# The last pair's stores move into the final stage, and the weighing units follow the samples they read

### What does this kernel compute?

```python
def _L1_conv_ref(x, W_ref, b_ref, W_ws, b_ws):
    off = conv(x, W_ref) + b_ref                       # offsets of 4 places per channel
    offs = concatenate([off, zeros, 2.0 * center - off], axis=-2)   # 9 places
    coords = offs + base
    samp = _grid_sample_zeros(x, coords[..., 0], coords[..., 1])
    scr = samp.transpose(3, 4, 0, 1, 2).reshape(B, Hh, Ww, Cc, KE)  # a plain reshape of (c, k, b, y, x)
    out = jnp.einsum('bhwck,ck->bhwc', scr, W_ws) + b_ws
    return out.transpose(0, 3, 1, 2) + x
def _L2_conv_ref(x, w1, b1, w2, b2):                   # L3 is the same with its own weights
    return conv(relu(conv(x, w1) + b1), w2) + b2 + x
x = _L0_conv_ref(x, ...); x = _L1_conv_ref(x, ...); x = _L2_conv_ref(x, ...); x = _L3_conv_ref(x, ...)
```

### What was edited?

The last pair's stores are issued in the last stage, half of them by SyncE and half by GpSimd's queue. The units are sorted by the last pair that they read, and start at turn 10 instead of 17; 22 lie in the loop and 10 in the last stage (5 of image 2 and 5 of image 3). The inputs of these 10 have buffers of their own, and those that need no sample of the last pair are loaded at the end of the loop's stage. The wait for the cleared pads moves from the start of the last stage to layers 1 and up.

```diff
+def last_pair_of(u):
+    each = UNIT * 128 * TERMS // PIX
+    return max(n // (PLACES * BATCH) * (BATCH // PAIR) + n % BATCH // PAIR for n in range(u * each, (u + 1) * each))
+def unit_order():
+    return sorted(range(OWN * (SIDE // 8)), key=last_pair_of)
+def first_unit_at():
+    return last_pair_of(unit_order()[0]) + 2
+def weighed_late():
+    return unit_order()[OWN_CH * (BATCH // PAIR) - first_unit_at():]
...
         def unit_of(q):
-            return q - DELAY if q >= DELAY else None
+            return q - FIRST_AT if q >= FIRST_AT else None
...
             pairs(sp, body)
-            store(PAIRS - 1)
-            samples_written(PAIRS)
+            for n, u in enumerate(weighed_late()):
+                sp.dma_start(last_of.x_in[:, n].rearrange("p r w -> p (r w)"), unit_lines(residual, u)).then_inc(last_of.x_loaded, 16)
+            samples_written(PAIRS - 1)
+            for n, u in enumerate(weighed_late()):
+                if last_pair_of(u) < PAIRS - 1:
+                    sp.dma_start(last_of.taken[:, n], unit_samples(samples, u)).then_inc(last_of.taken_loaded[n], 16)
...
-        UNITS_AFTER = [[FIRST]] + [[u for u in (FIRST + 2 * c - 1, FIRST + 2 * c) if u < LAST] for c in range(1, len(CONVS))]
+        UNITS_AFTER = {1: [0], 3: [1, 2], 4: [3, 4, 5], 5: [6, 7, 8], 6: [9]}
+        UNITS_AFTER = [UNITS_AFTER.get(k, []) for k in range(len(CONVS))]
...
         @block.sync
         def _(sp):
-            for u in range(FIRST, LAST):
-                s, i = u % SLOTS, u // UNITS
-                since(sp, unit_done, u - SLOTS - FIRST + 1)
-                sp.dma_start(taken[s][:], flat[u]).then_inc(taken_loaded[s], 16)
...
+            b, c = images(LAST_PAIR)
+            sp.dma_start(samples[c, FIELD, b, :].rearrange("b (h w) -> h b w", w=SIDE), last_of.centre_v[:]).then_inc(rest_stored, 16)
+            for r in range(GROUP):
+                for s in range(2):
+                    sp.dma_start(half_fields(samples, b, c, r, 0)[s], lanes(last_of.value_off, r, s)).then_inc(off_stored, 16)
+            sp.wait_ge(off_stored, LAST_PAIR * OFF + OFF // 2)
+            sp.wait_ge(sym_stored, OFF // 2)
+            for m in range(FIELD):
+                sp.dma_start(samples[c, m, b, 0:SIDE],
+                             last_of.value[m * QUARTER + USED:m * QUARTER + USED + PAIR, 0:SIDE]).then_inc(rest_stored, 16)
+            sp.wait_ge(rest_stored, (LAST_PAIR + 1) * REST)
+            for n, u in enumerate(LATE):
+                if last_pair_of(u) == LAST_PAIR:
+                    sp.dma_start(taken[:, n], unit_samples(samples, u)).then_inc(taken_loaded[n], 16)
...
         @block.gpsimd
         def _(pool):
+            b, c = images(LAST_PAIR)
+            for r in range(GROUP):
+                for s in range(2):
+                    pool.dma_start(half_fields(samples, b, c, r, FIELD + 1)[s], lanes(last_of.value_sym, r, s)).then_inc(sym_stored, 16)
+            for n in range(len(LATE)):
+                pool.wait_ge(taken_loaded[n], 16)
...
         @block.tensor
         def _(pe):
-            pe.wait_ge(pads_zero, 4)
...
                 if layer:
                     wait_finished(pe, layer - 1, i)
+                    pe.wait_ge(pads_zero, 4)
                 else:
-                    since(pe, unit_done, (i + 1) * UNITS - FIRST)
+                    since(pe, unit_done, units_of(i))
...
             for k, (layer, i) in enumerate(CONVS):
-                if k:
-                    for u in UNITS_AFTER[k + 1] if k + 1 < len(CONVS) else []:
-                        sum_unit(u)
                 if layer % 2:
                     add_inputs(k)
-                if k:
-                    for u in UNITS_AFTER[k]:
-                        finish_unit(u)
+                for n in UNITS_AFTER[k]:
+                    finish_unit(n)
+                for n in UNITS_AFTER[k + 1] if k + 1 < len(CONVS) else []:
+                    sum_unit(n)
```

More of the change, by code:

```diff
@@ L1450, in images, with __init__, sb, half_fields @@
     return slice(q % in_channel * PAIR, (q % in_channel + 1) * PAIR), q // in_channel
-def weighed_early():
-    per_channel = BATCH // PAIR
-    return OWN_CH * per_channel - (per_channel + 1)
+def last_pair_of(u):
[7 more added lines that the diff above has]
+    return unit_order()[OWN_CH * (BATCH // PAIR) - first_unit_at():]
+class Last:
+    def __init__(self, nc, ctx):
+        def sb(n, shape):
+            return ctx.enter_context(nc.sbuf_tensor(f"last_{n}", shape, F32))
+        sem = semaphores(nc, ctx, "last")
+        FULL, late = nc.NUM_PARTITIONS, len(weighed_late())
+        self.centre_v = sb("centre_v", [SIDE, PAIR, SIDE])
+        self.value, self.value_off, self.value_sym = (sb(n, [FULL, COLS]) for n in ("value", "value_off", "value_sym"))
+        self.taken = sb("taken", [FULL, late, UNIT, TERMS])
+        self.x_in = sb("x_in", [UNIT * CH, late, 2, PAD])
+        self.off_stored, self.rest_stored, self.x_loaded = sem("off_stored"), sem("rest_stored"), sem("x_loaded")
+        self.taken_loaded = [sem(f"taken_loaded{n}") for n in range(late)]
+REST = 16 * (1 + FIELD)
+OFF = 16 * 4 * GROUP
+def half_fields(samples, b, c, r, first):
+    return samples[c, first:first + FIELD, b.start + r // 2, :].rearrange(
+        "m (k h s e x) -> s e m k h x", h=2, s=2, e=2, x=COLS // 2)[:, r % 2]
+def lanes(t, r, s):
+    at = r * QUARTER + 8 * s
+    return t[at:at + 8, :].rearrange("p (h x) -> p h x", h=2)
+def unit_samples(samples, u):
+    flat = samples.rearrange("c k b x -> (c k b x)").rearrange("(u t p k) -> u p t k", t=UNIT, p=128, k=TERMS)
+    return flat[u]
+def unit_lines(residual, u):
+    units = SIDE // 8
+    return residual[u // units * CH:(u // units + 1) * CH, u % units * 8:(u % units + 1) * 8, :].rearrange(
+        "c (t r) w -> t c (r w)", r=2)
 class Ready:
@@ L1531, with sample_and_weigh @@
 PICK_SCALE = -1.0 / ONE
-def sample_and_weigh(nc, own, residual, planes, signs, samples, ready):
+def sample_and_weigh(nc, own, residual, planes, signs, samples, ready, last_of):
     with ExitStack() as ctx:
@@ L1578, in sample_and_weigh @@
         UNITS = SIDE // UNIT_ROWS
-        DELAY = IN_C + 1
-        assert UNITS * OWN == PAIRS
+        ORDER, FIRST_AT = unit_order(), first_unit_at()
+        assert all(last_pair_of(ORDER[n]) <= FIRST_AT + n - 2 for n in range(PAIRS - FIRST_AT))
         UNIT_P = UNIT * CH
@@ L1589, in sample_and_weigh @@
         centre_u = sb("centre_u", [SIDE, PAIR, SIDE])
[L1590 to L1593, removed]
+        centre_v, value, value_off, value_sym = last_of.centre_v, last_of.value, last_of.value_off, last_of.value_sym
         taken = [sb(f"taken{s}", [FULL, UNIT, TERMS]) for s in range(2)]
@@ L1609, in sample_and_weigh @@
         LAY_AT = 2
-        off_stored, rest_stored = sem("off_stored"), sem("rest_stored")
-        REST = 16 * (1 + FIELD)
+        off_stored, rest_stored = last_of.off_stored, last_of.rest_stored
         SPLITS = 3
         SIDES = 2 * GROUP
-        OFF = 16 * 2 * SIDES
         taken_loaded = [sem(f"taken_loaded{s}") for s in range(2)]
@@ L1679, in store @@
                     for r in range(GROUP):
-                        fields = samples[c, first:first + FIELD, b.start + r // 2, :].rearrange(
-                            "m (k h s e x) -> s e m k h x", h=2, s=2, e=2, x=HALF)
                         for s in range(2):
-                            lane = r * QUARTER + 8 * s
-                            sp.dma_start(fields[s, r % 2], t[lane:lane + 8, :].rearrange("p (h x) -> p h x", h=2)
-                                         ).then_inc(off_stored, 16)
+                            sp.dma_start(half_fields(samples, b, c, r, first)[s], lanes(t, r, s)).then_inc(off_stored, 16)
                 sp.wait_ge(off_stored, (q + 1) * OFF)
@@ L1689, in store, with load_unit @@
                                  value[m * QUARTER + USED:m * QUARTER + USED + PAIR, 0:SIDE]).then_inc(rest_stored, 16)
-            flat = samples.rearrange("c k b x -> (c k b x)").rearrange("(u t p k) -> u p t k", t=UNIT, p=FULL, k=TERMS)
             def samples_written(n):
                 sp.wait_ge(rest_stored, n * REST)
[L1697 to L1701, removed]
+            def load_unit(n, s):
+                sp.dma_start(taken[s][:], unit_samples(samples, ORDER[n])).then_inc(taken_loaded[s], 16)
+                sp.dma_start(x_in[s][:].rearrange("p r w -> p (r w)"), unit_lines(residual, ORDER[n])).then_inc(x_loaded[s], 16)
             def body(q, slot, before, after, unit):
@@ L1712, in body @@
                     samples_written(q - 1)
-                    load_unit(unit, 1 - slot)
+                    load_unit(unit, unit % 2)
                 if after:
@@ L1944, in sum_terms @@
                     if u:
-                        dve.wait_ge(line_done, lines_by((u + DELAY - 1) * STEPS + CENTRE_AT))
+                        dve.wait_ge(line_done, lines_by((u + FIRST_AT - 1) * STEPS + CENTRE_AT))
```

(78 more changed lines are left out.)

### Where does the old version spend its time?

How to read it: one execution, slowest core, us unless ns; L and a number is a source line. 1 busy time by engine, 2 the same in 40 slices (tenths; PEclk the granted TensorE clock), 3 DMA queues, 4 the chain that set the end, 5 groups by cost and what they waited for, 6 DMA issues and landing times. The chain is left out here.

```text
span 2742.9 us, 53125 instructions; the slowest of 8 cores (2692.5 to 2742.9 us)
## 1 busy us (share of the span) xinstructions
PE 2493.4 (91%) x20484; PEld 1323.2 (48%) x20484; DVE 1637.6 (60%) x2588; ACT 1450.0 (53%) x1782; POOL 905.6 (33%) x1248
## 2 busy tenths in 40 slices
PE   1888889999999969889968499999999999999969
PEld 0333348888888848677832133333333333333322
DVE  7143316666655656555645466666666777777742
ACT  2243432222212223333313599999999999999920
POOL 1111111100001100000033466666666666666631
PEclk9999999999999989999989699999999999999989
DMA  7898870222211468999569221111111111111121
GB/s 214 261 302 275 296 217 13 54 46 43 44 39 39 135 151 236 220 256 258 166 145 300 91 38 26 26 26 27 26 25 31 36 35 35 35 36 36 32 64 42
DMA packets 234994, 300.20 MB, mean 109 GB/s; under 512 B 113732, under 2 KB 183512, under 8 KB 215768
## 3 DMA queue, kind: packets, MB, share of 16 engines
q1 hardware_dynamic: 202968, 251.54, 32.6%
q10 hardware_dynamic: 25600, 23.55, 3.2%
q0 software_dynamic: 6176, 21.72, 3.0%
HBM read 249.05 MB, written 46.68 MB: 108 GB/s over the span
## 5 line engine op out<-in xcount | busy, mean ns | idle before, releaser
L1862 ACT ACTIVATE smp_away<-smp_t 128x1024 int32<-128x1024 f32 (+1 forms) x1056 | 1008.2, 1012 | 64.1 <-PE smp_t L1771 44.8
L1873 DVE SCALAR_TENSOR_TENSOR smp_picked<-smp_away,smp_line 128x512 f32<-128x512 int32 x1024 | 657.7, 683 | 320.6 <-PE smp_line L1805 314.3
L1972 POOL TENSOR_SCALAR smp_near<-smp_away 128x512 f32<-128x512 int32 (+1 forms) x1056 | 672.2, 639 | 392.3 <-ACT smp_away L1862 372.0
L1805 PE MATMUL smp_line<-smp_near,ready_image 64*64 64x512 f32 (+1 forms) x4352 | 546.6, 576 | 1.6 <-DVE smp_picked L1873 0.5
L1767 PE MATMUL smp_t<-ready_coords,ready_spread 64*64 64x512 bf16 x2048 | 406.3, 390 | 39.8 <-PEq L37 38.1
L1771 PE MATMUL smp_t<-ready_coords,ready_spread 64*64 64x512 bf16 x2048 | 402.2, 390 | 0.0
L1826 PE MATMUL smp_value_ps<-smp_picked,ready_fold 128*32 128x256 f32 x4096 | 327.2, 391 | 0.8 <-DVE smp_picked L1873 0.8
L671 PE MATMUL att_proj<-feats_coarse,att_w_coarse 128*128 128x512 f32 x768 | 306.0, 398 | 8.3 <-DMA att_bias_rows<-in_conv_w_b_dram 8.3
L673 PE MATMUL att_proj<-feats_fine,att_w_coarse 128*128 128x512 f32 x768 | 300.2, 391 | 0.0
L672 PE MATMUL att_proj<-feats_coarse,att_w_fine 128*128 128x512 f32 x768 | 299.7, 390 | 0.0
L1767 PEld LDWEIGHTS smp_t<-ready_coords,ready_spread 64*64 64x64 bf16 x2048 | 112.9, 105 | 378.4 <-issue 185.3
(11 more groups left out here) (214 smaller groups left out, 2793.4 us busy)
## 6 DMA issues: line engine op xcount, KB each, us to landing
fr_slots<-in_Wv_w_dram SPq DMA_DIRECT2D x64, 1024.0 KB, 7.6
late_rows<-in_Wout_w_dram SPq DMA_DIRECT2D x64, 1024.0 KB, 8.7
planes<-off_out ACTq DMA_DIRECT2D x8, 1536.0 KB
ready_coords<-planes SPq DMA_DIRECT2D x256, 48.0 KB
attended<-exp_lines ACTq DMA_DIRECT2D x32, 264.0 KB, 14.6
off_x_in<-attended SPq DMA_DIRECT2D x16, 528.0 KB
w_ring<-in_pool_pixels_dram SPq DMA_DIRECT2D x16, 512.0 KB, 5.2
fr_x<-in_tokens_dram POOLq DMA_DIRECT2D x16, 512.0 KB, 9.3
```

The costliest lines, as they stand in the source:

```text
L1805: last = pe.matmul(line[half * SIDE:(half + 1) * SIDE, 0:n], image[slot][i * SIDE:(i + 1) * SIDE, :], rhs, start=True, stop=True)
L1862: act.activation(away[step % AWAY_RING][:, :, 0:n], t_ps[s][:, :, 0:n], ACT.Abs, scale=ONE).then_inc(away_done, 1)
L1873: dve.scalar_tensor_tensor(to, by, ONE, line, ALU.subtract, ALU.mult).then_inc(picked_done, 1)
L1972: pool.tensor_scalar(near[w % X_RING][:, 0:n], away[step % AWAY_RING][:, 0, 0:n], -1.0 / ONE, 1.0, ALU.mult, ALU.add).then_inc(weight_done, 1)
```

### How fast was the old version?

| what | value |
|---|---|
| time, median of 3 runs | 2737.48 us (2735.57 to 2942.56) |
| profiled execution: time, span | 2744.64 us, 2742.9 us |
| spans of the 8 cores | 2692.5 to 2742.9 us |
| TensorE, VectorE, ScalarE, GpSimd busy | 91%, 60%, 53%, 33% |
| 2400 to 2450 us (loop): TensorE, VectorE, ScalarE, GpSimd busy | 49.97, 36.04, 46.85, 32.29 us of 50 |
| granted TensorE clock, 2600:2620, 2620:2640, 2640:2660, 2660:2680 | 1.00, 0.76, 0.73, 1.00 |
| first DMA issue of the last stage | 2643.78 us |
| a load of one unit's samples in the last stage, median to landing | 3.8 us |
| 16 issues by GpSimd in a row, early in the program | 7.73 us |

### What was expected?

The prediction took TensorE to bound the sampling loop and to wait on the last pair's stores in the tail. Its terms, 14 + 2.5 + 1.5 = 18 us saved, gave 2720 us, range 2712 to 2732.

### Faster or slower?

Faster: a run takes 0.65% less time than it did.

The kernel got faster: 2740.04 us before, 2723.42 us after (medians of 7 runs each), ratio 0.9935 with a 95% interval of 0.9912 to 0.9957. That is 17.8 us by the ratio, 16.6 us by the medians. The profiled execution has a span of 2721.2 us; its slowest core is core 6.

A forecast was written before the change was run, and what follows sets the result against it.

The forecast's parts named there:

- first convolution earlier against the last centre copy: Start of last stage: without the stores in its path the first convolution starts at 2631.3 us, 14 us earlier, loop growth included.
- loop longer by seven units: Sampling loop: seven more units, each turning one 128x128 block in 0.33 us on TensorE, add 2.3 us.
- first convolution shorter: Last stage: with a pause of some 5 us instead of 19, 2 to 3 us of lower-clock loss comes back.
- fewer units, no gap later in the stage: Last stage: seven fewer units and a 1.5 us gap ahead of the images' second half give 1 to 2 us.
- The stage change: Between the last split and the first convolution: about 0.7 us, as between the stores' landing and the first load before.
- The term for the clock: First convolution: a pause of some 5 us instead of 19 gives back 2 to 3 us lost to lower granted clock.
- The stores beside the convolutions: Last stage: stores landed near 2641 us, loads near 2645, late terms weighed near 2648, needed by 2653; about 4 us spare.
- The feared way to a slower kernel: Last stage: stores land 15 us later, or GpSimd's issuing delays its products; convolutions wait, only loop growth stays: 2740 us.

### Why was the prediction right, and where a term was off?

**Main cause.** The kernel got faster, with a ratio of 0.9935, because the last pair's stores no longer stand between the sampling loop and the first convolution. Before, TensorE waited 19.2 us there while SyncE issued 21 stores and their landing was awaited; after, 3.4 us. With the stores put back and all else as changed, the kernel took as long as before (ratio 0.9994 [0.9969, 1.0019], pause 17.7 to 18.0 us). With the stores moved and the units in the order of their number, it had the whole gain (0.9936 [0.9901, 0.9970], against 0.9935 [0.9912, 0.9957] with both parts). In every kernel tried with the stores moved, the inputs of the late units were loaded early into buffers of their own; whether the gain comes without that is not shown.

The forecast of 2720 us (2712 to 2732) rested on a sum of 18 us. Below, the loop is the time from the first to the last copy of the centre samples, one copy in each turn; the tail runs from the last of these copies to the last output copy. Term by term, as means over the eight cores:

| step | forecast, us | measured, us |
|---|---|---|
| first convolution earlier against the last centre copy | 16.3 | 15.7 (23.96 to 8.28) |
| loop longer by seven units | -2.3 | -2.5 (1040.9 to 1043.4) |
| first convolution shorter | 2 to 3, as clock | 1.5 (8.79 to 7.33) |
| fewer units, no gap later in the stage | 1 to 2 | 1.8 (84.75 to 82.94) |
| sum | 18 | 16.5 |

The times differ by 17.8 us by the ratio (its interval gives 11.8 to 24.1) and by 16.6 us by the medians, so these stretches account for the difference within its noise. Of the 15.7 us of the first step, 14.5 go with the stores: with them put back the first convolution started 22.75 us after the last centre copy (mean), against 8.28 us. The other 1.2 us (23.96 to 22.75) go with the clearing of the pads, which now runs beside the first convolution; that part was not undone by itself.

**The stage change and the loop were right.** The forecast allowed 0.7 us from the last split to the first convolution; it took 1.2. That the loop would grow by the transposes alone was right too: TensorE bounds it, and 7 x 0.33 = 2.3 us against 2.5 measured. The 16.3 in the table is the forecast's 14 us plus this 2.3.

**The term for the clock was mis-sized, and its reason explains only a third of what came.** The forecast said that a pause of some 5 us instead of 19 would give back 2 to 3 us of the first convolution, as the granted clock would fall less. About 1.5 us came back, and only some 0.5 us of that can be the clock. On the core profiled before, 0.96 us between the first two convolutions was a late unit's transpose and the wait for its sum with the residual (0.30 and 0.66), which the changed order of work does without:

```profile
2653.37 0.30 PE L2136 MATMUL fin_turned<-ready_ident,fin_sums 128*64 128x128 f32 x1
```

The same wait, 0.66 to 0.67 us, stands on all eight cores; taking 0.96 us off everywhere leaves 7.8 us for the first convolution before, against 7.3 after. And with the stores put back, that is after a pause of 17.7 to 18.0 us, it took 7.0 to 8.4 us in two profiled runs (mean 7.8); after pauses of 3.1 to 3.4 us it took 6.9 to 8.2 us in four, all with the stores moved (mean 7.3). So the length of the pause is worth some 0.5 us, not 2 to 3. That 1.5 us came back at all is in part luck: two thirds of it belong to the late unit, which this term did not count. The windows of the kernel before (busy time of PE, PEld, DVE, ACT, POOL, then granted clock, DMA share, GB/s) and, below, of the changed kernel show it:

```profile
2627.00:2645.25 18.25, 0.00 (x0) 0.00 (x1) 2.45 (x6) 0.00 (x0) 0.00 (x0) 0.59 0.08 18
2645.25:2648.00 2.75, 2.75 (x4) 1.20 (x5) 0.00 (x0) 0.00 (x0) 0.00 (x0) 0.50 0.75 203
2648.00:2651.00 3.00, 3.00 (x6) 0.79 (x6) 0.68 (x1) 0.00 (x0) 2.15 (x2) 0.55 0.87 240
2651.00:2654.30 3.30, 2.67 (x13) 0.57 (x9) 0.63 (x3) 0.69 (x1) 2.07 (x2) 1.00 0.68 203
```

```profile
2623.65:2627.03 3.38, 0.01 (x1) 0.04 (x1) 2.08 (x3) 0.00 (x0) 0.00 (x0) 1.00 0.40 110
2627.03:2630.00 2.97, 2.97 (x5) 1.20 (x6) 1.20 (x4) 0.00 (x0) 2.41 (x5) 0.61 0.18 40
2630.00:2632.00 2.00, 2.00 (x7) 0.47 (x7) 0.00 (x0) 0.00 (x0) 2.00 (x5) 0.72 0.27 60
2632.00:2634.16 2.16, 2.16 (x12) 0.39 (x8) 0.28 (x1) 0.00 (x0) 1.85 (x2) 1.00 0.17 38
```

Before, the grant was 0.50, the 1.2 GHz level, when the convolution began, and rose under it. After, it was still 1.00, the 2.4 GHz level, through the pause, fell when the convolution had begun, and was back at 1.00 some 5 us later: the loss of clock came after the short pause and not in it. The Trainium skill, in "TensorE: Matmul & The Clock Gate", Part 1, says that the throttled state is the default and that activity releases it; the trace agrees, with 0.50 after the long pause and 1.00 some 6 us into the convolutions.

**The stores beside the convolutions fitted, as forecast.** Loads that depend on them went out 9.1 us after the first convolution's start (forecast some 14), their first two products were ready after 13.6 and 15.7 us (forecast near 17 for the first), and TensorE transposed them after 23.6 us, so here the forecast was a few us too cautious. The feared way to a slower kernel, convolutions that wait for late stores, did not occur: TensorE's only wait in the last stage is the 3.4 us ahead of it. Even with all 16 long stores on SyncE's queue, and the late loads 5 us later, the tail stayed at 98.2 to 99.0 us.

**What the forecast did not split.** It took the new order as part of one change. The order brings no time by itself. With it the tail is 0.9 us shorter than with the units by number (98.6 and 99.4 us, means), and the loop 2.1 us longer (1043.3 and 1041.2): six transposes that the order moves from the tail into the loop cost TensorE more there than they save, some 1.2 us over the two stretches, which is too little for the ratios to show. What the stores' move does need, by the reads in the code, is that the first convolutions' images are complete when the loop ends; the order by number, with one unit more in the loop than before, gives that too.

### What carries over to other kernels?

At the border of two stages, look for work that the next stage's first instructions do not read, and let it run beside them: here 21 stores held back convolutions that read none of them, and 14.5 us came from that alone. Moving work from a tail into a loop gains nothing when the same engine bounds both; price it on that engine in both places (here six transposes lengthened the loop by 2.1 us and shortened the tail by 0.9). When TensorE has been idle, its first work afterwards may still be slow after a short pause (here 7.3 us for the first convolution after 3.4 us, against 5.47 later on), so do not book a recovered clock as gain without a row that shows it.

### What did the runs show of the hardware that was not expected?

- The granted clock of TensorE was 1.00 during a pause of 3.4 us and fell to 0.61 and 0.72 only in the convolution that followed, which took 7.1 us against 5.47 later on. Over all cores the first convolution took 7.3 us on average after pauses of 3.1 to 3.4 us and 7.8 us after pauses of 17.7 to 18.0 us: most of the loss is there after the short pause too.
- A burst of 21 loads in SyncE's queue, ahead of a turn's ordinary loads and stores, made a loop bound by TensorE 2.7 to 5.7 us longer (1043.9 to 1046.9 us against 1041.2 with the same loads spread): VectorE waited 3.2 us for a store that stood behind them, and the granted clock fell to 0.94 in the next 30 us.
- The start of the loop differs between the cores of one execution by up to 57 us (1519 to 1576 us for the first centre copy in the run with all the stores on SyncE's queue), while loop and tail agree within about a microsecond on most cores. A change of this size is read from such stretches and not from spans.
